# Pair products of a recommendation tower: one 64x128 tile of TensorE per half of the array, or four of 64x32

## What was changed

Each matmul of a pair step becomes four, on 32 of the 128 stationary columns each. The eight matmuls of a step take the four column groups in turn and, within one, the two halves of the array. They write the same PSUM rows as before, and the last one still gives the step's signal.

```diff
+QUARTER = 32
...
                 w = lo % (WRING * SLOT) * P
-                for h in (0, 1):
-                    half = slice(h * DIM, (h + 1) * DIM)
-                    if step[0] == "row":
-                        s = step[2]
-                        last = nc.tensor.matmul(u[:, b, h, :], emb[half, base + t, s * P:(s + 1) * P],
-                                                weights[half, w:w + FT * P], start=True, stop=True)
-                    else:
-                        x = emb[half, base + step[1] + (h if step[0] == "half" else 0), :]
-                        last = nc.tensor.matmul(u[:, b, h, :], weights[half, w:w + P], x, start=True, stop=True)
+                for q in range(0, P, QUARTER):
+                    for h in (0, 1):
+                        half = slice(h * DIM, (h + 1) * DIM)
+                        out = u[q:q + QUARTER, b, h, :]
+                        if step[0] == "row":
+                            s = step[2]
+                            last = nc.tensor.matmul(out, emb[half, base + t, s * P + q:s * P + q + QUARTER],
+                                                    weights[half, w:w + FT * P], start=True, stop=True)
+                        else:
+                            x = emb[half, base + step[1] + (h if step[0] == "half" else 0), :]
+                            last = nc.tensor.matmul(out, weights[half, w + q:w + q + QUARTER], x,
+                                                    start=True, stop=True)
                 last.then_inc(u_ready, 1)
```

## What the kernel has to compute

```python
e = jnp.stack([tbl_0[ids[:, 0]], ..., tbl_39[ids[:, 39]]], axis=1)     # [2048, 40, 64]
i_idx, j_idx = np.triu_indices(40, k=1)
viW = jnp.einsum('bpd,pde->bpe', e[:, i_idx, :], W)                    # W [780, 64, 64]
z = jnp.einsum('bpe,bpe->bp', viW, e[:, j_idx, :])
h = jnp.concatenate([z, dense_ctx], axis=1)                            # [2048, 796]
h = jnp.maximum(h @ W_top1 + b_top1, 0.0)                              # 512
h = jnp.maximum(h @ W_top2 + b_top2, 0.0)                              # 256
y = h @ W_top3
```

## Where the time went without the edit

| | |
|---|---|
| time, median of 3 runs | 1342.13 us (1341.23 to 1343.37) |
| the profiled execution's own time | 1341.33 us |
| its span | 1339.5 us |
| TensorE matmuls busy | 1240.3 us (93%), 6032 records |
| TensorE weight loads busy | 428.6 us (32%), 6032 records |
| VectorE busy | 920.9 us (69%) |
| ScalarE busy | 1056.2 us (79%) |
| GpSimd busy | 605.3 us (45%) |
| chain that ended last | PE 71%; ACT 19%; POOL 6%; issue 3%; DMA 1% |

### Its profile

The page is one execution under the profiler, slowest core; times in us unless marked ns, Lnnn a source line. Parts: engine busy times, 40 slices in busy tenths (PEclk is TensorE's granted clock), DMA queues, the critical chain, the costliest instruction groups (busy, mean ns, idle before and its releaser), DMA issues.

```text
span 1339.5 us, 23225 instructions
## 1 busy us (share of the span) xinstructions
PE 1240.3 (93%) x6032; PEld 428.6 (32%) x6032; DVE 920.9 (69%) x803; ACT 1056.2 (79%) x8285; POOL 605.3 (45%) x647
## 2 busy tenths in 40 slices
PE   1368999999979999999999999999999999999988
PEld 0123333333323333333333333333333333333333
DVE  0136889888636767778866767778876767778950
ACT  0037999999747888999968888989976887989971
POOL 6776443337775336667765556667760000000000
PEclk9978999999989999999999999999999999999999
DMA  3113222122313212232222222232231201211001
GB/s 126 36 27 84 57 66 62 61 65 58 104 27 93 65 50 79 76 87 76 66 72 82 65 79 71 66 85 77 56 102 47 64 28 58 64 64 51 31 1 43
DMA packets 48334, 86.16 MB, mean 64 GB/s; under 512 B 13765, under 2 KB 13765, under 8 KB 48201
## 3 DMA queue, kind: packets, MB, share of 16 engines
q1 hardware_dynamic: 23616, 53.75, 12.2%
q0 software_dynamic: 20560, 21.34, 7.5%
q10 hardware_dynamic: 4024, 9.58, 2.4%
HBM read 84.61 MB, written 0.01 MB: 63 GB/s over the span
## 4 chain that ended last, share of the span: by engine, by line
PE 71%; ACT 19%; POOL 6%; issue 3%; DMA 1%; DVE 0%; ACTq 0%; DVEq 0%; POOLq 0%
PE u L529 29%; ACT row_prod L400 17%; PE zacc L544 15%; PE u L525 13%; PE tacc L585 7%; POOL gathered L339 4%; POOL first_fields L339 2%; PE u L503 2%; PE tacc L588 2%; PE u L585 1%; ACT emb L365 1%; DMA gathered<-tbl,index 1%; PE u L588 1%; PE tacc L592 0%; DMA index<-ids 0%
## 5 line engine op out<-in xcount | busy, mean ns | idle before, releaser
L400 ACT ACTIVATE row_prod<-row_prod 128x64 f32<-128x64 f32 x4096 | 978.8, 245 | 71.6 <-DVE row_prod L461 69.9
L474 DVE TENSOR_TENSOR prod<-u,emb 128x1024 f32<-128x1024 f32 x544 | 650.6, 1216 | 367.8 <-PE u L529 367.3
L400 ACT ACTIVATION_READ_ACCUMULATOR row_prod<-row_prod 128x1 f32 x4096 | 783.0, 191 | 0.0
L339 POOL DMA_INDIRECT gathered<-tbl,index x512 | 483.0, 943 | 330.9 <-DVE prod L474 139.0
L529 PE MATMUL u<-emb,weights 64*128 64x512 f32 x2176 | 571.5, 623 | 4.6 <-ACT emb L365 4.3
L461 DVE TENSOR_TENSOR row_prod<-u,first_fields 128x1024 f32<-128x1024 f32 x256 | 310.6, 1213 | 4.9 <-PE u L525 4.5
L529 PEld LDWEIGHTS u<-emb,weights 64*128 64x128 f32 x2176 | 189.2, 188 | 336.4 <-DVE prod L474 170.8
L525 PE MATMUL u<-weights,emb 64*128 64x512 f32 x1024 | 276.7, 617 | 0.0
L544 PE MATMUL zacc<-prod,band 128*32 128x512 f32 x2176 | 268.9, 599 | 0.1
L339 POOL DMA_INDIRECT first_fields<-tbl,index x128 | 120.9, 944 | 69.1 <-issue 34.1
L365 ACT ACTIVATE emb<-u 128x1024 f32<-128x1024 f32 x40 | 40.7, 1018 | 137.5 <-PE u L503 137.5
(11 more groups left out here) (25 smaller groups left out, 69.8 us busy)
## 6 DMA issues: line engine op xcount, KB each, us to landing
weights<-w_pairs SPq DMA_DIRECT2D x164, 320.0 KB
gathered<-tbl,index POOLq DMA_INDIRECT x512, 2.4
w12s<-w_top ACTq DMA_DIRECT2D x16, 448.0 KB, 3.5
first_fields<-tbl,index POOLq DMA_INDIRECT x128, 2.4
w12s<-w_top ACTq DMA_DIRECT2D x8, 256.0 KB, 2.6
index<-ids POOLq DMA_DIRECT2D x1, 320.0 KB, 5.0
z<-dense ACTq DMA_DIRECT2D x4, 32.0 KB, 1.8
y<-h ACTq DMA_DIRECT2D x4, 2.0 KB
```

Source lines behind the costliest of these rows:

```text
L339: pool.indirect_dma_start(out=to, out_offset=None, in_=tables[2 * t + e], in_offset=bass.IndirectOffsetOnAxis(ap=index[:, col:col + 1].bit ...
L400: last = nc.scalar.activation(x, x, ACT.Copy, accum_out=row_sums[:, s, q:q + 1])
L474: nc.vector.tensor_tensor(prod[:, (c * len(COLUMNS) + m) % PRING, :, :], products, x, ALU.mult).then_inc(prod_ready, 1)
```

## Forecast, written ahead of the run

The prediction took TensorE to bound the kernel, with 71% of the chain of waits; 10 us from shorter bare loads and 3 us from loads that waited for VectorE gave 1342 - 13 = 1329 us, range 1303 to 1420 us.

## On the chip

About level: a run takes 0.14% more time than it did.

The changed kernel takes 1344.30 us (median of 34 executions, 1342.59 to 1345.95) against 1342.52 us before: ratio 1.0014, 95% interval 1.0009 to 1.0019. That is 1.8 us more, inside the band of 0.2% either way. The profiled execution took 1344.31 us, its span 1342.5 us against 1339.5; that of the kernel before was 1.2 us quicker than its median, so the spans differ by more than the medians.

What follows compares the result with a forecast made beforehand.

Steps and rivals of the forecast that it cites:

- eight tiles stream side by side: In a pair step, eight tiles of 64x32 run together as the sums' column tiles do; a step still takes 0.86 us.
- The shortage of instructions: Pair steps of 16 loads and 16 matmuls: at 35 ns each, 1.12 us a step, 1490 us in all; slower had 0.34.
- the bare weight load shrinks by 0.08 us: At returns to pair steps, eight small loads are through in 0.16 us, four large ones in 0.30; chain 0.079 us less.
- these 0.079 us off the path at every return to the pairs: About 176 returns (136 sums, 40 transposes) save 0.079 us each: 13.9 us, of which 71% counts, 10 us.
- The 71%: TensorE's share of the chain of waits, taken as the part of its saved time that counts: 10 of 13.9 us.
- the further 3 us for loads that waited for VectorE: Loads held back by VectorE elsewhere than at the returns may give 3 us more, an estimate.

## Afterwards

### Why the prediction was wrong

The prediction was 1329 us, 13 us faster; the kernel became 1.8 us slower, 1344.3 us, a change within 0.2%. That lies inside the stated range of 1303 to 1420 us, but on the other side of the time before, so the range does not speak for the mechanism.

- **That eight tiles stream side by side was right.** Two undisturbed pair steps take 1.72 us before and after, and the larger of the two groups of pair matmuls is busy for 567.0 us against 571.5 with four times as many records.
- **That TensorE could be fed was right.** The shortage of instructions, the prediction's strongest way to a slower kernel, did not come: the 16 load records and 16 matmul records of a step go through in its 0.86 us, 27 ns each.
- **That the bare weight load shrinks by 0.08 us was right, for the first tile.** Its second pass starts 0.455 us after the step's first load instead of 0.535.
- **The step that failed is the one that took these 0.079 us off the path at every return to the pairs (176 x 0.079 x 71% = 10 us).** VectorE multiplies each step's result, and can start only when the last tile is done and its signal has come. The eighth tile starts 0.047 us behind the first, where the second of two starts 0.007 us behind, and VectorE starts 0.107 us after the last matmul record's end instead of 0.047. So -0.080 + 0.040 + 0.060 = +0.020 us from the step's first load to VectorE's product, 1.198 against 1.178 us by the median. This is the main cause of the measured outcome. Over the 165 returns there are (not 176) it makes 3.3 us; in 26 of them the signal came later still, another 2.6 us. Some of this comes back: runs of one to four pair steps, which TensorE ends itself, became 1.2 us shorter together, runs of five and six 4.2 us longer, 3.0 us in all, as the spans differ; the medians differ by 1.8 us. With four tiles of 64 columns the three terms came to -0.053 + 0.013 + 0.020 = -0.020 us, load to product took 1.158 us, and the kernel ran in 1340.1 us, 0.19% faster than before (0.10 to 0.29%). The signal's own record is as late as VectorE's start is, so the lateness arises on TensorE's side; how much of it is real lateness of the last matmul, whose end the profile only models, was not separated.
- **The 71% were the wrong weight, and the further 3 us for loads that waited for VectorE did not show up.** In the long runs, 102 of six pair steps each, the path is a loop: a sum, the first pair step behind it, four products of VectorE at one every 1.13 us, the next sum. Later steps of a run are paced by VectorE, and what TensorE gains there is waited away: a step that waits for a buffer takes 1.13 us before and after. The same 0.21 us of additional TensorE work in each of these 102 runs cost 18.2 us in the first step of the run (1361.0 us) and 0.35 us, inside its interval, in the second (1343.1 us). The chain's 71% on TensorE include steps drawn out by waiting for a buffer: 1.01 and 1.13 us where an undisturbed one takes 0.86.
- **What the loop does not cover** are short runs. With the first step of each run left at 128 columns and the others at 32, the loop of the long runs was that of the kernel before by the median, yet the kernel took 1347.5 us, 4.7 us more than before. Of 3.9 us that the trace shows between the first product of the first run and that of the last, 3.2 stand in 31 runs of two to four steps, where the change of tiling inside the run stood bare, 0.10 to 0.16 us each by the medians.
- **What stays open** is why some signals came later still. With eight tiles, 143 of the 601 pair steps that end before GpSimd's last gather of embeddings, at 1009 us, have a signal over 0.01 us later than the usual 0.084 us after the last matmul record, and none of the 194 behind it; with two tiles none has. That ties it to the gathers in time; its cause was not tested.

The Trainium skill, "TensorE: Matmul & The Clock Gate", section "The cost: per-tile semaphore tail", has a tail that grows by 4.7 ns for each tile when only the last one signals. The traces here agree in kind and not in size: 0.047, 0.067 and 0.107 us with two, four and eight tiles, 10 ns for each. By this figure of the Trainium skill eight tiles would lose 28 ns to it against two, and the sum per return would be -0.080 + 0.040 + 0.028 = -0.012 us, an estimate; the measured 60 ns decide.

The same page of the Trainium skill, section "LDWEIGHTS (loading the stationary operand)", has a load last its columns divided by 1.2, in ns. The traces agree in the differences: going from 128 to 64 to 32 columns, the first tile's second pass comes 53 and then 27 ns earlier, as 64/1.2 and 32/1.2 are. The records of the loads are 186, 133 and 106 ns long, some 79 ns more than that at each width.

### What to carry to other kernels

When a consumer waits for the last of several tiles, count three terms before splitting them further: the bare load that shrinks, the later start of the last tile, and the later signal. Here their sum was best with four tiles (1.158 us), and with eight it was worse than with two (1.198 against 1.178). Before a saving on the busiest engine is counted, look where its consumer is idle: nearly all of VectorE's waits here were for the first step of a run, so in the long runs only that step's latency counted, whatever the share of TensorE in the chain. Two pair steps took 1.72 us with two tiles a step and with eight: the two half-array tiles already covered the array, so splitting their columns could win nothing in streaming.

### What the runs showed of the hardware

- Eight tiles of 64x32 side by side sustain 32 TensorE records (16 weight loads, 16 matmul passes) in 0.86 us.
- Tiles of one step start 6.7 ns apart, and VectorE's product starts 10 ns later after the last matmul record for each further tile: 47, 67 and 107 ns with two, four and eight. VectorE starts 23 to 24 ns behind the signal's own record in all three.
- With eight tiles 143 of 795 signals were later still, by up to 0.25 us, all of them while GpSimd still issued gathers; with two tiles none was.
- A weight-load record has a part that does not depend on its columns: 186, 133 and 106 ns (medians) for 128, 64 and 32 columns. The differences come to 0.83 ns a column, which leaves some 79 ns.
